# Graph layer and mixture of experts: order of the first five steps, and an earlier load of W2

## The diff under test

Three lists are reordered for the steps below SOON = 5, where expert tiles begin with step 3. On TensorE `ranks(i - 1)` goes ahead of `rows_t(a)` and `layer2(a - 1)`. On ScalarE `share` and `zn_of` go ahead of `scaled(a)`. On VectorE `places(i - 1)` goes ahead of `rows_back(a - 1)`. On SyncE's queue the loads of W2 and the padding of the buckets are moved: the first four experts and the padding are issued in step 0 once the last raw gather has landed (before: in step 1, behind the store of tile 0), the other four in step 1 behind the store of tile 0 (before: in step 2, behind the store of tile 1).

```diff
--- before.py
+++ after.py
@@ -248,11 +248,14 @@
             for i in range(NT - 1):
                 if i >= 1:
                     store(i - 1)
-                for e in range(4 * i - 4, min(4 * i, E)):
-                    if e >= 0:
+                if i == 0:
+                    sp.wait_ge(gathered[NQ - 1], 16 * Q)
+                    for e in range(E // 2):
                         out_weights(e)
-                if i == 1:
                     padding()
+                elif i == 1:
+                    for e in range(E // 2, E):
+                        out_weights(e)
                 a, b = tiles_of(i + 1)
                 if a is not None:
                     weights(a)
@@ -754,10 +757,12 @@
                     zn_scale_of(i - 1, 2 * i + 2)
                     add_group(2 * i)
                     route(i - 1, 2 * i + 3)
-                if a:
+                if a and not soon:
                     rows_back(a - 1)
                 if i >= 1:
                     places(i - 1)
+                if a and soon:
+                    rows_back(a - 1)
                 if soon:
                     add_group(2 * i)
                     for g in range(2 * i + 2 if i else 3, 2 * i + 4):
@@ -898,12 +903,12 @@
                 a, b = tiles_of(i)
                 if i >= 1:
                     z_copy(i - 1)
-                if a is not None:
-                    scaled(a)
                 if 1 <= i < SOON:
                     share(i - 1)
                     zn_of(i - 1)
-                elif i >= 1:
+                if a is not None:
+                    scaled(a)
+                if i >= SOON:
                     zn_of(i - 1)
                     share(i - 1)
                 if a is not None:
@@ -1085,11 +1090,13 @@
                     group(2 * i, range(CG // 2, CG))
                     if i >= 1:
                         logits(i - 1)
+                if 1 <= i < SOON:
+                    ranks(i - 1)
                 if a is not None:
                     rows_t(a)
                 if a:
                     layer2(a - 1)
-                if i >= 1:
+                if i >= SOON:
                     ranks(i - 1)
                 if a is not None:
                     layer1(a)
```

## What the kernel has to compute

```python
def gnn(xn, src, dst, adj, w_nbr, w_own, bias):
    h = xn @ w_nbr
    agg = segment_sum(adj[:, None] * h[src], dst, num_segments=3125)
    return agg + xn @ w_own + bias

def ffn(xt, Wr, br, ln_g, ln_b, W1, b1, W2, b2):          # E=8, D=256, H=1024
    top_p, top_idx = top_k(softmax(xt @ Wr + br), 2)
    weights = top_p / top_p.sum(-1, keepdims=True)
    xn = (xt - mean(xt)) * rsqrt(var(xt) + 1e-5)
    xe = xn[None] * ln_g[:, None] + ln_b[:, None]
    h = gelu(einsum('end,edh->enh', xe, W1) + b1[:, None])
    y = einsum('enh,ehd->end', h, W2) + b2[:, None]
    ...                                                    # weighted sum of the two chosen experts' rows

x = x + gnn(layernorm(x), src, dst, edge_weight, ...)
x = x + ffn(layernorm(x), ...)
```

## The kernel as it stood

| | before |
|---|---|
| median of 3 runs | 772.2 us (771.39 to 776.62) |
| profiled execution, its own time / span | 770.88 us / 769.0 us |
| PE (matmul) busy | 677.7 us (88%) |
| PEld (weight load) busy | 639.8 us (83%) |
| GpSimd (POOL) busy | 518.8 us (67%) |
| VectorE (DVE) busy | 468.7 us (61%) |
| ScalarE (ACT) busy | 249.8 us (32%) |
| DMA moved | 159.47 MB, mean 207 GB/s |

### Profiler output for the unedited kernel

How to read it: one execution, slowest core, us unless ns; L and a number is a source line. 1 busy time by engine, 2 the same in 40 slices (tenths; PEclk the granted TensorE clock), 3 DMA queues, 4 the chain that set the end, 5 groups by cost and what they waited for, 6 DMA issues and landing times. The chain is left out here.

```text
span 769.0 us, 15899 instructions
## 1 busy us (share of the span) xinstructions
PE 677.7 (88%) x4820; PEld 639.8 (83%) x4820; DVE 468.7 (61%) x2552; ACT 249.8 (32%) x756; POOL 518.8 (67%) x524
## 2 busy tenths in 40 slices
PE   0475789999999999998998999999899999999993
PEld 0364679899999989998898998989888898899993
DVE  7977657756766576557556655855666475776110
ACT  3841023223423233332224232223323223344341
POOL 7767756777777777777777777777777775322211
PEclk9997679999999999999999999999999999999997
DMA  9869955776677557666756675576667566576641
GB/s 289 289 238 276 401 182 173 240 210 198 202 224 240 167 179 245 222 180 186 241 175 181 232 233 171 180 246 189 173 225 238 168 179 220 141 212 211 182 139 17
DMA packets 59080, 159.47 MB, mean 207 GB/s; under 512 B 10928, under 2 KB 36784, under 8 KB 50928
## 3 DMA queue, kind: packets, MB, share of 16 engines
q1 hardware_dynamic: 29856, 93.17, 35.3%
q0 software_dynamic: 29136, 65.23, 30.9%
HBM read 136.80 MB, written 21.56 MB: 206 GB/s over the span
## 5 line engine op out<-in xcount | busy, mean ns | idle before, releaser
L315 POOL DMA_INDIRECT G<-tab,idx x368 | 353.5, 961 | 113.2 <-issue 110.3
L878 ACT ACTIVATE hid_t<-ps_h,wx 128x128 f32<-128x128 f32 x440 | 125.4, 368 | 340.1 <-PE ps_h L1056 340.1
L991 PE MATMUL ps_agg<-S,G 128*128 128x128 f32 x1568 | 202.4, 288 | 33.3 <-DMA G<-tab,idx 29.2
L991 PEld LDWEIGHTS ps_agg<-S,G 128*128 128x128 f32 x1568 | 193.7, 203 | 38.5 <-DMA G<-tab,idx 33.5
L1056 PE MATMUL ps_h<-xe_t,wx 128*128 128x128 f32 x1760 | 208.9, 277 | 0.3 <-ACT xe_t L866 0.3
L1056 PEld LDWEIGHTS ps_h<-xe_t,wx 128*128 128x128 f32 x1760 | 205.2, 193 | 2.1 <-issue 0.4
L1072 PE MATMUL ps_o<-w_sb,hid_t 128*128 x880 | 199.2, 379 | 0.6 <-issue 0.4
L1072 PEld LDWEIGHTS ps_o<-w_sb,hid_t 128*128 128x128 f32 x880 | 163.0, 190 | 20.9 <-issue 1.0
L371 POOL DMA_INDIRECT out<-y,y_idx x55 | 88.7, 1612 | 82.7 <-DVE y L744 59.3
L509 DVE TENSOR_SCALAR S<-iota_f,rel,wgt_sb 128x128 f32<-128x128 f32 x392 | 124.7, 361 | 0.0
L741 DVE TENSOR_TENSOR y<-ps_o,wx 128x256 f32<-128x256 f32 x55 | 23.3, 424 | 132.3 <-PE ps_o L1072 125.9
(11 more groups left out here) (118 smaller groups left out, 574.3 us busy)
## 6 DMA issues: line engine op xcount, KB each, us to landing
wx<-W1x SPq DMA_DIRECT2D x55, 1158.0 KB, 6.0
w_sb<-W SPq DMA_DIRECT2D x8, 1024.0 KB, 14.2
xe<-buckets SPq DMA_DIRECT2D x55, 129.0 KB, 5.4
G<-tab,idx POOLq DMA_INDIRECT x368
xs<-x SPq DMA_DIRECT2D x5, 640.0 KB, 10.6
tab<-wx SPq DMA_DIRECT2D x5, 640.0 KB, 7.6
out<-xs SPq DMA_DIRECT2D x25, 128.0 KB
buckets<-pad SPq DMA_DIRECT2D x8, 129.0 KB, 17.1
```

The lines of the kernel that those rows point to most:

```text
L315: pool.indirect_dma_start(out=to, out_offset=None, in_=rows, in_offset=bass.IndirectOffsetOnAxis(ap=at, axis=0)).then_inc(done, 16)
L878: act.activation(hid_t[:, (k * KH + j) * P:(k * KH + j + 1) * P], ps_h[:, j // 4, j % 4 * P:(j % 4 + 1) * P], ACT.Gelu, bias=wx[:, w * WX ...
L991: last = pe.matmul(ps_agg[:, g % 2, d * P:(d + 1) * P], G[:, s * D + d * P:s * D + (d + 1) * P], S[:, s * P:(s + 1) * P], start=(k == 0 an ...
```

## Forecast, written ahead of the run

The prediction took GpSimd, without slack from 200 to 400 us, to bound the kernel. Two scatter waits less their usual issue time, 4.88 + 2.60 - 0.60 = 6.9 us, taken from 772.2 gave 765.3 us, range 761 to 770.

## Timing with the edit

The kernel now needs 0.89% less time.

| | before | after |
|---|---|---|
| median | 772.87 us (769.32 to 776.62, 20 runs) | 765.41 us (762.98 to 769.70, 20 runs) |
| ratio after / before | | 0.9911, 95% interval 0.9898 to 0.9925 |
| profiled execution, own time / span | 770.88 / 769.0 us | 765.21 / 763.4 us |
| PE busy | 677.7 us | 673.9 us |
| GpSimd busy | 518.8 us | 520.1 us |

The kernel became faster by 0.9% by the ratio, 6.9 us of 772.87; the medians lie 7.5 us apart, the two profiled executions 5.7. In the timeline of POOL after the change (columns as in the earlier trace rows), the three scatters of the earlier trace rows are the first three lines here; the last two are those of tiles 4 and 5.

What follows compares the result with a forecast made beforehand.

Steps and rivals of the forecast that it cites:

- GpSimd bounds the steps: From 200 to 400 us GpSimd has no slack (199.6 of 200 us), so its losses in the first steps show at the end.
- The change takes the waits away by its orders: Scatters waiting for places(2) and places(3), 4.88 and 2.60 us: the change removes the orders on PE and VectorE behind them.
- The sum: Two scatter waits in the first steps without their usual 0.30 us each: 6.9 us off 772.2, giving 765.3 us.
- Late gathers come sooner: W2 started about 10 us earlier, at DMA share 0.43, should bring late gathers (4.33 us at 76.34) and bucket rows sooner.
- PE reaches the expert tiles perhaps 10 us earlier: With gathers and bucket rows sooner, PE gains perhaps 10 us (an estimate); makes room, but GpSimd sets the pace again.
- The other side: W2 and padding crowd gathers of groups 3 and 4, tile 1 slips, GpSimd waits 8 to 9 us; end near 774.

Runs made afterwards that it cites:

- the longer PE filler: Against the changed kernel, in step 10 PE transposes one expert tile's rows 26 times in place of once: 768.44 us, ratio 0.9957 to the kernel before.
- The shorter PE filler: Against the changed kernel, in step 10 PE transposes one expert tile's rows 13 times in place of once: 767.49 us, ratio 0.9939 to the kernel before.

## Afterwards

### Why the prediction came out right in time and wrong in its cause

The main cause: before the change the load of W2 and the padding of the buckets kept the DMA queues full from 48 us on, and the gathers of steps 2 and 3, the first bucket rows and W1 of the first expert tiles came into that backlog, which lasted until 98 us. Begun at 37 us, in a stretch where DMA was busy to 0.37, the last of W2 lands by about 81 instead of 90 us, W1 and the bucket rows are asked for from 80.10 us on (81.65 before), and the first two loads of W1 land 6.5 us after their issue instead of 14.1. PE starts its first expert layer at 95.02 instead of 101.72 us and the ranks of tile 2 at 90.75 instead of 100.81 (with the earlier loads alone at 92.76), and GpSimd, which sets the pace of the 25 steps, hardly waits before the scatters of tiles 2 and 3 into the buckets (0.30 and 0.60 us instead of 4.88 and 2.60).

The earlier loads alone took 764.22 us, W2 alone 763.23, the padding alone 764.72, beside medians of 770.8 to 772.4 us of the kernel before on the same chips; the whole change took 765.41. The reordering alone took 773.15 beside 772.43 us: it gains nothing. Not shown is how much of the gain came through W1, how much through the bucket rows and how much through the gathers.

- **GpSimd bounds the steps, so its idle time in the first steps is what counts.** Right. A filler that held GpSimd up by 5.0 us in step 10 made the changed kernel 5.2 us longer. A PE filler of 5.5 us in the same step left the distance from an early to a late scatter of GpSimd at 427.85 us against 427.81 without it; the time rose by 3.0 us all the same, of which the profile shows 1.7 ahead of the filler, so PE is not shown to be free.
- **The change takes the waits away by its orders, with the earlier W2 as a help.** This is the step that failed. The waits went because of the earlier loads. With the orders alone GpSimd's wait before the scatter of tile 2 fell from 4.88 to 1.90 us, but those of tiles 3 and 4 rose from 2.60 to 4.61 and from 0.46 to 3.43 us: it only reached sooner the place where the rows or their places were not ready. At tile 3 the places came sooner, but the normalised rows of the same scatter did not. Here an order could shorten a wait only down to the pace of what feeds it, and that hung on PE, which with the orders alone still waited for gathers (2.48 and 2.12 us) and got its first bucket rows at 101.31 us (before 100.04). With the earlier loads alone and the old orders the two waits were 0.30 and 0.48 us.
- **The sum: two waits, 4.88 + 2.60 - 0.60 = 6.9 us.** The two shrank by 4.58 and 2.00, so 6.6 us. Around them, the wait at tile 0, which the prediction took as unchanged, shrank by 1.70 us, but the gathers ahead of it began 0.87 us later (37.10 against 36.23), and the wait at tile 4 grew by 1.43. 6.58 + 1.70 - 0.87 - 1.43 = 6.0 us; 5.5 us are left at tile 5 in the profiled executions and 5.6 at the end, against 6.9 by the ratio of all runs. The terms left out nearly cancelled, and the two waits that were counted went for another reason than the one given: that the sum came out is luck.
- **Late gathers come sooner.** Half wrong. PE's wait for group 5 stayed (5.43 us until 76.00 us, before 4.33 until 76.34), while the queues were still full (9 tenths of share); its second wait of 1.09 us and the 1.16 us in group 6 went, and PE's wait for the first bucket rows fell from 2.81 to 0.43 us.
- **PE reaches the expert tiles perhaps 10 us earlier.** Near. The first rows came 8.5 us earlier, the first layer 6.7 us, as it stood 3.03 us behind ScalarE's new order (0.64 with the old order and the same loads). The prediction gave this no price ("that makes room"), and it is what carried the gain.
- **The other side: W2 crowds groups 3 and 4, and GpSimd waits 8 to 9 us at tile 1.** It did not come: PE waited 0.95 us for group 4 and none for group 3, and the scatter of tile 1 started at 75.23 us with 0.30 us of idle time, 0.85 us sooner than before.

A note on reading these rows: GpSimd's record of a gather lasts about 0.95 us, however late its data comes. The last gather of group 5 was issued at 69.79 us before the change, and PE still waited for that group at 81.20. The Trainium skill says the same (Perfetto Trace Analysis, section DMA Instruction — SWDGE (GPSIMD)): the recorded end is that of writing the descriptors, not of moving the data. The trace agrees, with the 0.95 us beside more than 10 us until the group had come.

### What to carry to other kernels

Find the engine without slack in the long middle (busy time plus the issue time between its instructions), list its waits in the first steps, and ask of each what feeds it; a reordering that only let it reach the next unready input sooner was worth nothing here. Look at DMA share by slices before the steady state: a one-time load belongs in the idle stretch ahead of the first urgent transfer, and here it was enough to bring forward either of its two parts. When a change has two parts, run each alone before crediting the one that looks like the point of it: here, as far as the runs can tell, one part did everything, and either half of that part would have done.

### What the runs showed of the hardware

- The padding, eight transfers of 129 KB in rows of 1,032 bytes, takes much DMA time for its 1 MB. In the kernel before, the queues run at 128 to 182 GB/s with 9 tenths of share from about 64 to 72 us, between stretches of mostly 350 to 420 GB/s while W2 and W1 load. With the padding alone moved to 37 us, the stretch from 37 to 48 us shows 206 GB/s at a share of 0.85, where before it was 108 GB/s at 0.38; with W2 alone there it is 359 GB/s at 0.93. Gathers run in all of these stretches, so their part in it is not separated. Issued at 37 us, ahead of W2, a transfer of the padding landed in 4.6 us (median), before the change, behind 4 MB of W2, in 17.1. The Trainium skill (DMA: Bandwidth & Descriptors, section Bandwidth) gives 138 GB/s for a 64 KB load and 341 for 1 MB, measured from HBM into SBUF and issued by GpSimd, and calls transfers under 64 KB descriptor-dominated. No run here tests these figures: the padding's transfers are larger than 64 KB, go to HBM and are issued by SyncE.
- The same second layer on PE took 5.40 us at 152.53 us with the orders alone and 3.71 us before the change; the granted clock of 140 to 160 us was 0.91 there and 1.00 in the same stretch before the change; 0.91 is a mean of its two levels, 1.2 and 2.4 GHz.
- In the run with the longer PE filler PE waited 2.81 us for gathers before 620.56 us, and the granted clock of 620 to 640 us was 0.91; in the changed kernel it waited 0.72 us there, and the clock was 1.00. The shorter PE filler and the earlier loads alone show the same pair (2.73 and 2.69 us, 0.91), but with GpSimd's filler a wait of 2.15 us stood beside a clock of 1.00. Whether the wait brought the clock down was not tried.
- The time of one kernel goes with the granted clock averaged over the run, as a share of full speed: the changed kernel's seven runs at 0.974 to 0.978 took 762.98 to 765.57 us, its four at 0.963 to 0.966 took 767.64 to 769.70. The gain is there at equal clock too: medians of 769.0 against 772.2 us (4 and 20 runs) at 0.963 to 0.966, 764.7 against 770.7 (8 and 7 runs) at 0.972 to 0.977. Whether the clock makes the time or the waits make both is not shown.
